# Early-fusion transformer layer: stationary up weights in the experts, and a new order of the attention step

### What is the reference?

```python
h = concat([cls, patches @ W + b, txt], axis=1)           # 16 x 178 x 192
h = h + attention(layernorm(h))                           # 12 heads of 16, softmax(q k^T * scale + 1) v, out projection
x = layernorm(h)
logits = x @ router_w.T + biases(x)                       # 8 experts
g, idx = top_k(logits, 2); gates = softmax(g)
for each expert e:
    W1 = w_fast1[e] + m_gate1[e] * w_slow1[e] + h_fast1[e]     # 192 x 768
    W2 = w_fast2[e] + m_gate2[e] * w_slow2[e] + h_fast2[e]     # 768 x 192
    y = square(relu(x @ W1 + b1[e])) @ W2 + b2[e]
    out += gates_of(e) * y
return h + out
```

### Which lines change?

In the experts, the up projection takes the weights as stationary operand and the transposed rows as moving one, in twelve products of 128 columns into two banks; the upper 128 channels are six products, the lower 64 channels six products on half of the rows, with the weights of the one half of the hidden columns in partitions 0 to 63 and of the other in 64 to 127. The hidden tile then comes out transposed, and its six transposes are gone. The bias is applied in six ReLU activations of 128 columns instead of through a row of ones. VectorE copies the up weights of each block from the expert's place into one of two fixed tiles, and keeps gate and token number of a block in a small tile, so that loading rows no longer waits for the adds of earlier blocks.

In attention, the projections of a step stand in its first units and the transposes for the next sequence in its last; the scores come one step after the projections instead of two, and every later stage one step earlier too; the values are taken two units at a time, with four buffers of exponentials instead of two; the value bias is folded into the output projection's weights; the copies of rows into the lists, of routing products and the negation of the maxima go from VectorE to ScalarE; the running counts and the gate and token columns go from VectorE to GpSimd; routing is spread over two steps. Weight loads are begun at the end of a step's queue, in odd steps, in several parts.

```diff
-WCOLS = 2 * H + HC * C
+HH = H // 2
+UPC = H + HH + HC
+WCOLS = UPC + HC * C
...
-        probs = sb("probs", [HT, 2, 2, T])
+        probs = sb("probs", [HT, UR, 2, T])
...
+        up_w = [sb(f"up_w{i}", [128, UPC]) for i in range(2)]
...
-        FIRST, LAST = -1, B + 5
+        FIRST, LAST = -2, B + 5
...
-            return s // 2 - 1 if s % 2 == 0 and 2 <= s < 2 + 2 * E else None
+            return (s - 3) // 2 if s % 2 and 3 <= s < 3 + 2 * E else None
...
-                if on(e):
-                    load_fast(e)
-                    if e:
-                        sp.wait_ge(wprep, e)
-                    load_slow(e)
...
+                e = weight_turn(s + 2)
+                if on(e):
+                    if e > 1:
+                        sp.wait_ge(hebb_in, 48 * (e - 1))
+                    load_fast(e)
+                e = weight_turn(s - 1)
+                if on(e):
+                    if e:
+                        sp.wait_ge(up_prep, e)
+                    load_slow(e, slice(0, 2), slow_up_in)
+                    if e:
+                        sp.wait_ge(down_prep, e)
+                    load_slow(e, slice(2, 3), slow_down_in)
...
-                    sp.wait_ge(add_done, 16 * (j - 3))
+                    sp.wait_ge(idx_ok, j - 3)
+                    sp.wait_ge(sx_ps, j - 3)
...
-                f, g, m, bk, r1, r0 = (batch(s, o) for o in (0, 1, 2, 3, 4, 5))
+                pr, f, g, bk, r1, r0 = (batch(s, o) for o in (-1, 0, 1, 2, 3, 4))
...
-                SCORES = ((0, 1), (2,), (3,), (4,), (5, 6), (7,), (8,), (9,), (10, 11), (), (), ())
+                SCORES = ((0, 1), (2,), (3, 4), (5,), (6, 7), (8,), (9, 10), (11,), (), (), (), ())
...
-                    if on(bk) and u:
+                    if on(bk) and u and u % 2 == 0:
+                        if u == 10 and on(f):
+                            pe.wait_ge(qk_lo_ok, 3 * n(f))
+                        values(u - 2)
                         values(u - 1)
+                    if u < 3 and on(f):
+                        project(u)
...
-                    if u in (2, 3) and on(f):
-                        project_v(u - 2)
+                    if u in (5, 6) and on(f):
+                        project_v(u - 5)
...
-            def up(j, par, guard, ew):
-                pe.wait_ge(sx_ok, 2 * j + 2)
+            def up(j, par, guard):
+                pe.wait_ge(sx_ok, 3 * j + 3)
+                pe.wait_ge(w1_ok, j + 1)
                 if guard:
                     pe.wait_ge(relu_ok, 2 * (j - 1))
-                for i, (c0, w) in enumerate(((0, 512), (512, 256))):
-                    o = U[i][par][:, 0:w]
-                    mm(o, sxa[par], experts[:, bass.ds(ew, 1), c0:c0 + w].rearrange("p a w -> p (a w)"), start=True, stop=False)
-                    last = mm(o, sxt[par][:], experts[0:CT + 1, bass.ds(ew, 1), H + c0:H + c0 + w].rearrange("p a w -> p (a w)"),
-                              start=False, stop=True)
+                for p in range(3):
+                    for x_ in range(2):
+                        c0 = (3 * x_ + p) * 128
+                        mm(U[x_][par][:, p * 128:(p + 1) * 128], up_w[par][:, c0:c0 + 128], sxa[par],
+                           start=(p == 0), stop=False, skip_group_check=True)
+                for p in range(3):
+                    for x_ in range(2):
+                        rows, c0 = slice(CT * x_, CT * x_ + CT), H + p * 128
+                        last = mm(U[x_][par][:, p * 128:(p + 1) * 128], up_w[par][rows, c0:c0 + 128], sxt[par][rows, :],
+                                  start=False, stop=(p == 2), skip_group_check=True)
                 last.then_inc(u_ps, 1)
-            def transpose_hidden(j, par, guard):
...
-                    last = mm(pV[:, 0:C], hidT[:, k, :],
-                              experts[:, bass.ds(ew, 1), 2 * H + k * C:2 * H + (k + 1) * C].rearrange("p a w -> p (a w)"),
+                    if k % 3 == 0:
+                        pe.wait_ge(hid_ok, 2 * j + 1 + k // 3)
+                    c0 = UPC + k * C
+                    last = mm(pV[:, 0:C], hid[par][:, k * 128:(k + 1) * 128],
+                              experts[:, bass.ds(ew, 1), c0:c0 + C].rearrange("p a w -> p (a w)"),
                               start=(k == 0), stop=(k == HC - 1))
...
-                sc.activation(relu[par][:, 0:512], pS[par][:], ACT.Relu).then_inc(relu_ok, 1)
-                sc.activation(relu[par][:, 512:768], pT[par][:, 0:256], ACT.Relu).then_inc(relu_ok, 1)
+                for k in range(HC):
+                    ins = sc.activation(relu[par][:, k * 128:(k + 1) * 128],
+                                        (pS if k < 3 else pT)[par][:, (k % 3) * 128:(k % 3 + 1) * 128],
+                                        ACT.Relu, bias=up_w[par][:, H + HH + k:H + HH + k + 1])
+                    if k % 3 == 2:
+                        ins.then_inc(relu_ok, 1)
...
-                    e = weight_turn(s - 1)
+                    e = weight_turn(s - 2)
                     if on(e):
-                        if u == 9:
+                        if u == 8:
                             dve.wait_ge(hebb_in, 48 * e + 48)
-                            dve.wait_ge(slow_in, 48 * e + 48)
+                            dve.wait_ge(slow_up_in, 32 * e + 32)
...
+                    e = weight_turn(s - 3)
+                    if on(e) and u == 8:
+                        dve.wait_ge(slow_down_in, 16 * e + 16)
+                        expert_part(2, e)
...
+            def stage_up(j, par):
+                e = dve.value_load(tabi[0:1, bass.ds(BLOCKS + j, 1)], min_val=0, max_val=E - 1)
+                v.tensor_copy(up_w[par][:].unsqueeze(1), experts[:, bass.ds(e, 1), 0:UPC]).then_inc(w1_ok, 1)
...
-            def ffn(t, r, guard, ahead=True):
+            def ffn(t, r, guard, guard_row, ahead=2):
                 j, par = 4 * t + r, r % 2
-                hidT_half(j, guard)
+                if ahead > 1:
+                    stage_up(j + 2, par)
                 if ahead:
                     square(j + 1, 1 - par, guard)
+                if ahead > 1:
+                    keep_gate_row(j + 2, (r + 2) % 4, t + (r + 2) // 4, guard_row)
```

More of the change, by code:

```diff
@@ L163, in build_program @@
         cand = sb("cand", [HT, 4, E])
+        both = sb("both", [HT, 4, E])
         cmx = sb("cmx", [HT, 4])
@@ L316, in build_program @@
         fe_in = small[0:HT, 576:592]
-        small_loads = 15
+        b1_in = small[0:E * HC, 592:720]
+        small_loads = 14
         PRE_LO = (2, 4)
@@ L381, in load_fast, with load_slow @@
                 for dst, src in expert_loads(expert(e), w_fast1, w_fast2, e):
[L382 to L387, removed]
+                    sp.dma_start(dst, src).then_inc(fast_in[e % 2], 16)
+            def load_slow(e, parts, done):
+                for dst, src in expert_loads(stage_s, w_slow1, w_slow2, e)[parts]:
+                    sp.dma_start(dst, src).then_inc(done, 16)
             def spread_heads(f):
@@ L392, in spread_heads @@
                 done = qk_in[f % NBUF]
-                for tile, q_parts, k_parts in ((qk_hi, (0, 2), (0, 1)), (qk_lo, (1,), (2,))):
+                for tile, ready, q_parts, k_parts in ((qk_hi, qk_hi_ok, (0, 2), (0, 1)), (qk_lo, qk_lo_ok, (1,), (2,))):
+                    sp.wait_ge(ready, 3 * n(f))
                     for g in q_parts:
@@ L687, in step @@
                 if on(bk):
+                    values(UNITS - 2)
                     values(UNITS - 1)
@@ L733, in down @@
+                last.then_inc(u_ps, 1)
+            def down(j, par, guard, ew):
                 if guard:
@@ L816, in step, with slot_channels @@
             def step(s):
-                pr, f, g, bk, r1, r0 = (batch(s, o) for o in (-1, 0, 1, 3, 4, 5))
+                pr, f, g, bk, r0 = (batch(s, o) for o in (-1, 0, 1, 2, 4))
                 k = pair_of(s)
+                def slot_channels(c):
+                    if c == 0 and k > 1:
+                        act.wait_ge(sc_done, 128 * (k - 1))
+                    i = (2 * k - 2) % 4
+                    sc.copy(slot_rows[0:HT, :, c, 0:C], xn2[:, i:i + 2].rearrange("p b a c -> p (b a) c")).then_inc(slot_cp, 1)
                 for u in range(UNITS):
@@ L821, in step @@
                         act.wait_ge(st_ps[u % UR], un(bk, u))
-                        if u >= 2:
-                            act.wait_ge(pv_ok[(u - 2) % UR], un(bk, u - 2))
+                        if u >= UR:
+                            act.wait_ge(pv_ok[u % UR], un(bk, u - UR))
                         elif bk:
-                            act.wait_ge(pv_ok[(UNITS - 2 + u) % UR], un(bk, UNITS - 2 + u, 1))
-                        sc.activation(probs[:, u % 2].rearrange("p h t -> p (h t)"), pT[u % 2][0:HT, 0:2 * T],
+                            act.wait_ge(pv_ok[u % UR], un(bk, UNITS - UR + u, 1))
+                        sc.activation(probs[:, u % UR].rearrange("p h t -> p (h t)"), pT[u % 2][0:HT, 0:2 * T],
```

(115 more changed lines are left out.)

480 lines of the change are left out of this document (206 added, 274 removed).

### Where does the old version spend its time?

The page is one execution under the profiler, slowest core; times in us unless marked ns, Lnnn a source line. Parts: engine busy times, 40 slices in busy tenths (PEclk is TensorE's granted clock), DMA queues, the critical chain, the costliest instruction groups (busy, mean ns, idle before and its releaser), DMA issues.

```text
span 837.5 us, 14149 instructions
## 1 busy us (share of the span) xinstructions
PE 721.5 (86%) x3997; PEld 531.2 (63%) x3998; DVE 415.3 (50%) x1210; ACT 256.8 (31%) x703; POOL 254.7 (30%) x333
## 2 busy tenths in 40 slices
PE   1826699899999989999999974599999999999993
PEld 1826466666666666666655653477777777777772
DVE  0442555577666767767565545043344433344431
ACT  1202233244443334443233320032223323223320
POOL 4011212225335161443506242122222222222222
PEclk9965857667777667787665785799999999999997
DMA  9322835656366673655665010212222222222221
GB/s 266 93 82 62 197 73 161 117 144 130 79 155 135 174 140 98 145 120 138 133 161 93 22 39 14 76 24 40 33 38 38 36 35 38 34 37 38 38 33 15
DMA packets 73676, 73.73 MB, mean 88 GB/s; under 512 B 10148, under 2 KB 64126, under 8 KB 73574
## 3 DMA queue, kind: packets, MB, share of 16 engines
q1 hardware_dynamic: 53404, 52.66, 24.2%
q0 software_dynamic: 18848, 19.66, 15.8%
q10 hardware_dynamic: 1376, 0.82, 0.5%
HBM read 45.48 MB, written 16.55 MB: 74 GB/s over the span
## 4 chain that ended last, share of the span: by engine, by line
PE 75%; DVE 7%; DMA 5%; issue 5%; ACT 4%; SPq 2%; POOL 1%; ACTq 0%; DVEq 0%; POOLq 0%
PE pV L736 11%; PE pQ L572 8%; PE pV L659 7%; PE pS L712 5%; PE pS L540 5%; PE pS L713 5%; PE pT L554 4%; PE pT L713 3%; PE pT L712 3%; PE pQ L727 2%; PE pR L727 2%; PE pT L514 2%; DMA stage_s<-in_L_attn_w_qkv 1%; PE pX L583 1%; ACT qk_hi L851 1%
## 5 line engine op out<-in xcount | busy, mean ns | idle before, releaser
L826 ACT ACTIVATE probs<-pT 89x356 f32<-89x356 f32 x192 | 88.9, 463 | 231.6 <-PE pT L554 231.4
L1090 DVE TENSOR_REDUCE mx<-pS 89x2 f32<-89x356 f32 x192 | 97.1, 519 | 106.0 <-PE pS L540 104.6
L1377 POOL DMA_INDIRECT out_rows<-work,xs x52 | 80.2, 1542 | 220.2 <-DVE work L1267 184.3
L1252 DVE TENSOR_TENSOR vboth<-stage_s 128x512 f32<-128x512 f32 x104 | 53.4, 556 | 171.1 <-ACT stage_s L897 171.1
L736 PE MATMUL pV<-experts,work 128*128 x624 | 110.2, 327 | 0.9 <-DVE work L1258 0.9
L736 PEld LDWEIGHTS pV<-experts,work 128*128 128x128 f32 x624 | 100.2, 190 | 1.3 <-issue 1.1
L540 PE MATMUL pS<-kdiag,qpack 96*89 96x356 f32 x192 | 88.3, 461 | 2.5 <-DVE mx L1090 2.1
L554 PEld LDWEIGHTS pT<-qpack,kdiag 98*89 98x89 f32 x384 | 75.0, 208 | 19.4 <-issue 10.3
L572 PE MATMUL pQ<-probs,vboth 89*32 89x178 f32 x512 | 86.8, 430 | 0.4 <-ACT probs L826 0.4
L554 PE MATMUL pT<-qpack,kdiag 98*89 98x178 f32 x384 | 81.9, 304 | 5.3 <-DMA qpack<-mT 5.3
L1321 POOL DMA_INDIRECT slots<-slot_rows,rowi x64 | 60.9, 952 | 35.6 <-DVE slot_rows L1211 18.9
(11 more groups left out here) (226 smaller groups left out, 1313.1 us busy)
## 6 DMA issues: line engine op xcount, KB each, us to landing
xs<-slots SPq DMA_DIRECT2D x52, 97.0 KB, 1.9
experts<-in_L_ffn_w_fast SPq DMA_DIRECT2D x8, 576.0 KB
stage_s<-in_L_ffn_w_slow SPq DMA_DIRECT2D x8, 576.0 KB, 7.9
experts<-in_L_ffn_h_fast POOLq DMA_DIRECT2D x8, 576.0 KB, 11.9
qpack<-qk_hi SPq DMA_DIRECT2D x32, 133.5 KB
kdiag<-qk_hi SPq DMA_DIRECT2D x64, 66.8 KB
experts<-in_L_ffn_w_fast SPq DMA_DIRECT2D x8, 384.0 KB
stage_s<-in_L_ffn_w_slow SPq DMA_DIRECT2D x8, 384.0 KB, 5.9
```

Source lines behind the costliest of these rows:

```text
L826: sc.activation(probs[:, u % 2].rearrange("p h t -> p (h t)"), pT[u % 2][0:HT, 0:2 * T], ACT.Exp).then_inc(ex_ok[u % UR], 1)
L1090: v.tensor_reduce(mx[:, :, pp, a], pS[u % 2][0:HT, 0:2 * T].rearrange("p (h t) -> p h t", h=2), AX.X, ALU.max).then_inc(mx_ok[u % UR], 1)
L1252: v.tensor_tensor(hid[par][:, cols], r_, r_, ALU.mult).then_inc(hid_ok, 1)
L1377: g.indirect_dma_start(out, bass.IndirectOffsetOnAxis(ap=xs[r][:, C + 1:C + 2].bitcast(U32), axis=0), ygate[r % 2], None, compute_op=ALU.a ...
```

### How long did it take before?

| | before |
|---|---|
| time, median of 3 runs | 835.56 us (830.26 to 839.63) |
| profiled execution: its own time, its span | 839.58 us, 837.5 us |
| TensorE busy | 721.5 us, 86% of the span |
| TensorE weight loads | 531.2 us, 63% |
| VectorE busy | 415.3 us, 50% |
| ScalarE busy | 256.8 us, 31% |
| GpSimd busy | 254.7 us, 30% |
| TensorE's share of the chain that ended last | 75% |

### What was expected?

TensorE was taken to bound both attention steps and expert blocks. From 835.6 us, 34 us for the expert blocks and 15 us for attention idle time were subtracted, giving 787 us, between 742 and 825 us.

### Faster or slower?

Faster: a run takes 9.5% less time than it did.

The changed kernel takes 754.52 us (median of four runs, 754.08 to 760.64) against 835.87 us before; the ratio is 0.905, with a 95% interval of 0.898 to 0.912. The forecast was 787 us. The profiled execution took 754.53 us, with a span of 752.7 us.

What follows compares the result with a forecast made beforehand.

Steps and rivals of the forecast that it cites:

- 34 us saved in the expert blocks: Expert blocks: the block falls from 5.45 to about 4.8 us, and 52 blocks save about 34 us.
- 15 us of recovered idle time in attention: Attention steps: the new order should recover about 15 of the 23 us in which TensorE is idle.
- TensorE sets the time in both stages: Both changed stages: TensorE busy 341.81 of 365 us in attention steps, 278.65 of 285 us in expert blocks.
- The expert block, sized 4.8 us: One expert block: six transposes (0.66 us) go, up projection stays about 2.61 us; 5.45 falls to about 4.8 us.
- a pace of 0.11 us for a full-row part with its load: Up projection: a 128-column step with its own load takes 0.11 us, read from the transposes (0.66 / 6).
- a pace of 0.16 us, as in the down projection: Up projection, strongest way to slower: loads pace 24 parts, 3.85 us, 30 us in all, 866 us; slower 0.07.
- 24 parts (twelve products, two matrix instructions each) at 0.11 us, 2.64 us: Up projection of a block: 24 x 0.11 = 2.64 us expected, about the 2.61 us it was.
- the overlap of half-row products: Up projection: if half-row products overlap in pairs, it takes less than 2.64 us; no size given.
- busy time: Attention steps: the matrix work is the same; only idle time and some of the fill can go.
- The shorter fill of the pipeline: Attention, start of the pipeline: some of the fill can go; no separate saving in the sum.
- The clock, which the prediction left at 0.71: Attention steps: mean granted clock stays at 0.71, as nothing in the rows says which order raises it.
- The end of the pipeline: Drain after attention: taken as unchanged, since routing is split but the last weights are merged later.

### Why was the prediction right in its direction and its range, and where it was too small?

The forecast was 787 us, from 34 us saved in the expert blocks and 15 us of recovered idle time in attention; measured were 754.52 us, 81 us less than before.

**The main cause.** About half of the gain is the expert stage, where the weights became the stationary operand of the up projection: put alone into the kernel before it brought 839.68 to 802.42 us, and shortened the stage from 300.0 to 258.2 us. Most of that (35.6 of 43.6 us in the changed kernel) needs the products on half of the array's rows to run on the two halves at once: with all of them on the same 64 rows the stage took 292.0 us instead of 256.4. Next come the values (softmax weights times value rows) taken two units at a time: 20.3 us when undone in the changed kernel (774.86 us), and 21 to 25 us when added to the new expert stage in the old order (777.58 us, where the stage alone took 802.42; 58.7 and 37.3 us less than the kernel before, each taken beside it). One step less between projections and scores is worth 12 us (766.77 us with the step put back). The remaining 10 us or so, the order within a step, the work moved to other engines and the time of the weight loads, were not separated.

**What bounds it.** The prediction held that TensorE sets the time in both stages, and that VectorE and ScalarE have room for the added work in a block. That was right: in 210 us of blocks TensorE's products waited 0.9 us for another engine. But a limit that the prediction did not name stands level with it: in the second half of the blocks the chain that ended last runs through GpSimd's adds of the rows to the output, one every 4.55 us.

**The expert block, sized 4.8 us, measured 4.57 us.** The removed transposes (0.66 us) and a pace of 0.11 us for a full-row part with its load came as predicted; a pace of 0.16 us, as in the down projection, which would have made the kernel slower, did not come. The mis-sized term is the up projection: 24 parts (twelve products, two matrix instructions each) at 0.11 us, 2.64 us, were taken as the likeliest, with the overlap of half-row products only as an aside; it measured 2.30 us, because twelve half-row parts take 0.87 us. Run one after the other on the same rows they take 1.53 us, and the up projection 2.96 us, more than the 2.64 us, since three steps at the changes between full-row and half-row products took 0.31 to 0.33 us from start to start where 0.22 us is usual. So without the overlap the forecast of 34 us would have been too large (the stage saved 8.0 us), with it it was too small: 43.6 us.

**Attention, sized 15 us, measured 41 us (10.9 until the first output projection, 34.6 in the steps, less 4.3 at the end).** Here the step itself failed: "the new order should recover about 15 of the 23 idle us". Idle time in the steps, from the first output projection to the last, grew from 27.2 to 39.6 us. The gain there came out of busy time, which fell from 334.76 to 287.82 us and which the prediction took as fixed because the matrix work was the same: each entry into the value products, which use 32 columns of the array, costs TensorE time, and pairs halve the entries. Taken singly in the changed kernel the values made the steps 355.3 us with 317.76 us busy, in pairs 327.4 us with 287.82 us busy. At the lower clock eight products in one run take 0.15 us less than in two runs of four, and a lead-in of 0.13 us falls away; at the higher clock the traces show 0.13 and 0.09 us. For six runs fewer in each of the 16 sequences that is an estimate of 21 to 27 us of the 30 us of busy time. The clock, 0.77 against 0.74, is worth up to 12 us (4% of 317.76 us); the two estimates together are more than the 30 us, and how they share it was not separated. The shorter fill of the pipeline, which the prediction named and gave nothing, brought the 10.9 us until the first output projection; with the step between projections and scores put back that one came 13.7 us later.

**The clock, which the prediction left at 0.71.** In the steps it rose from 0.73 to 0.77. The pairs go with a higher clock both ways: 0.72 to 0.76 when they were added to the new expert stage in the old order, 0.77 to 0.74 when they were undone, each read from one trace. The profile of the changed kernel shows it at half speed for 14 to 22 us behind each of the five waits of 4.3 to 5.9 us for the transfers that spread queries and keys over the heads; with somewhat over half of the weight bytes left out (15.5 of 28 MB) one such wait was left, the clock rose to 0.91 and the kernel took 691.96 us. So the change gave back part of what it could gain to transfers that weight traffic delays. That the scores now follow the projections by one step instead of two is not why: with the step put back TensorE still waited 25.7 us, for the next small transfer. What else in the change brought these waits was not separated. Long waits are not the only thing that lowers the clock: in the kernel before, without a wait over 2 us in the steps, it stood at 0.73.

**The end of the pipeline, from the last output projection to the first up projection, taken as unchanged,** grew by 4.3 us. That the last weights cause it was argued, not shown: with most of the slow and added weights left out it was still 42.5 us, against 44.4 us with them and 40.1 us before.

### What carries over to other kernels?

Where a product needs only half of the array's rows, lay the other half of its weights on the other rows and issue the two in turn into different banks: here twelve parts took 0.87 us instead of 1.53. Group products that use a narrow part of the array, as a change into and out of them costs TensorE time that no wait shows; a sum over idle time alone misses it: taking the values singly again cost 20.3 us with no more idle time. And a wait of TensorE is not paid by its length alone: look at the granted clock behind it, and at what bulk traffic is in flight with the small transfers that it waits for.

### What did the runs show of the hardware that was not expected?

- A wait of 4.3 to 8.7 us of TensorE was followed by 14 to 22 us at 1.2 GHz, in which TensorE was busy throughout: a stretch of 20 us at 2.4 GHz holds 164 matrix instructions, that of 21.7 us behind a wait of 4.79 us 109. In the same kernel the clock also fell for 13 and 19.5 us where no wait over 0.9 us stood ahead.
- A weight load is shown as lasting 191 ns, while parts that each need one follow at 0.11 us; the duration of a load is not its pace.
- The adds of the expert rows to the output, one after the other, are level with TensorE: the rows land 3.7 us (median) after the add is issued, which takes 1.74 us of that, and the next one starts 4.55 us after the last, where a block takes 4.57 us. The chain that ended last now runs through them for 11% of the span, where TensorE held it before.
